# Third chunk's choice and places moved behind the fourth chunk's attend, with unread products on TensorE

### Which function is being tuned?

```python
q, k, v = heads(layernorm(x) @ Wq.T + bq), heads(ctx @ Wk.T + bk), heads(ctx @ Wv.T + bv)
attn = softmax(where(mask == 0, -1e9, q @ k.T / sqrt(16)))        # 16 heads of 16
x = x + tanh(g_xattn) * ((attn @ v) @ Wo.T + bo)
xf = layernorm(x).reshape(2048, 256)
probs = softmax(xf @ Wg)                                          # 8 experts
topv, topi = top_k(probs, 2); gates = topv / sum(topv)
pos = running count of the expert over all tokens, in token order; keep = pos < 538
h = gelu(rows_of_expert @ W1 + b1); y = h @ W2 + b2               # 256 -> 1024 -> 256
x = x + tanh(g_ffn) * sum over the 2 choices of gate * keep * y[dest]
```

### What does the change do?

`choose` of the third chunk (c = 2) no longer runs in the fourth chunk's pair 6, but on VectorE right behind the fourth chunk's attend. Its product for the places moves on TensorE behind the fourth chunk's product with Wo and writes a bank of its own; its `place` runs in the fourth chunk's second norm, between the statistics and the wait for GpSimd's reciprocal root. GpSimd does that root first, then the third chunk's dispatch, then the fourth's. Three groups of products whose result nobody reads are added on TensorE: 10 at the end of the attention, 18 behind the place product, and 16 between the landing of the last store and the first expert's rows.

```diff
@@ -62,6 +62,8 @@
 def post_uses(c, j):
     steps = {1: [("at", c, 0), ("at", c, 1)], 2: [("wo", c, 0), ("wo", c, 1)],
              4: [("x2t", c, 0), ("x2t", c, 1)], 5: [("lg", c)], 7: [("pos", c)]}
+    if c == NCH - 2:
+        del steps[7]
     if j is None:
         return [u for s in sorted(steps) for u in steps[s]]
     return steps.get(j, [])
@@ -218,6 +220,7 @@
         s_qh, s_ql, s_qout, s_qin = sem("s_qh"), sem("s_ql"), sem("s_qout"), sem("s_qin")
         s_mp, s_m0, s_mrep = sem("s_mp"), sem("s_m0"), sem("s_mrep")
         full = sems("misc_full", 2)
+        s_pos = sem("s_pos")
         s_vf, s_pmk = sem("s_vf"), sem("s_pmk")
         mx_full, mx_free = sems("mx_full", 2), sems("mx_free", 2)
         pre_full, pre_free = sems("pre_full", PRE), sems("pre_free", PRE)
@@ -254,6 +257,10 @@
                     "m": (s_m0, c + 1), "mt": (s_mt, 3 * c + k + 1), "at": (s_att, KD * c + k + 1), "wo": (s_x2, 2 * c + k + 1),
                     "x2t": (s_x2t, KD * c + k + 1), "lg": (s_lg, c + 1), "pos": (s_pmk, c + 1)}[kind]
 
+        def positions_bank():
+
+            return ps[:, MX[0], :]
+
         def bank(name):
             return ps[:, MISC[turns[name][0]], :]
 
@@ -480,17 +487,17 @@
                         pool.dma_start(rows[e * CAP:(e + 1) * CAP, :], a["empty"]).then_inc(s_empty, 16)
                 if c == 1:
                     pool.dma_start(a["out"][TOK:TOK + CAP, :], a["empty"][:, 0:D]).then_inc(s_dump, 16)
-                if c >= 1:
+                if 1 <= c < NCH - 1:
                     dispatch(c - 1, range(1))
                 if c + 2 < NCH:
                     rsqrt(c + 2, ve, rstd, s_ve, s_rstd)
-                if c >= 1:
+                if 1 <= c < NCH - 1:
                     dispatch(c - 1, range(1, QT))
-                    if c + 1 < NCH:
-                        ids(c + 1)
+                    ids(c + 1)
                 if c + 2 < NCH:
                     add_bias(c + 2)
             rsqrt(NCH - 1, ve2, rstd2, s_ve2, s_rstd2)
+            dispatch(NCH - 2, range(QT))
             dispatch(NCH - 1, range(QT))
 
 
@@ -614,7 +621,7 @@
                             turn("xt", xt, s_xt, c + 1, [(s_ql, 2 * (c + 1))])
                         if j == 1:
                             q_high(c + 1)
-                    if c >= 1:
+                    if c >= 1 and not (c == NCH - 1 and j == 7):
                         post(c - 1, j)
                     if j == 7 and c + 1 < NCH:
                         m_rows(c + 1)
@@ -622,6 +629,8 @@
                         pv_out(c, j - 1)
                 pv_out(c, PAIRS - 1)
             for j in range(PAIRS):
+                if j == 2:
+                    gate_exp(NCH - 2)
                 post(NCH - 1, j)
 
 
@@ -698,7 +707,7 @@
             def lown(eng_out, full_):
                 return dve.tensor_tensor(eng_out, full_, hi(full_), ALU.subtract)
 
-            def norm(c, src, st, mvt, vet, rs, out, s_v_, s_r, s_out):
+            def norm(c, src, st, mvt, vet, rs, out, s_v_, s_r, s_out, between=None):
 
                 for i in range(QT):
                     mark(dve.bn_stats(st[:, i, :], src(i)))
@@ -707,6 +716,8 @@
                     mark(dve.bn_aggr(mvt[:, i, :], st[:, i, :]))
                 settle()
                 dve.tensor_scalar(vet[:].unsqueeze(2), mvt[:, :, 1:2], EPS, None, ALU.add).then_inc(s_v_, 1)
+                if between is not None:
+                    between()
                 dve.wait_ge(s_r, c + 1)
                 for i in range(QT):
                     dve.tensor_scalar(out(i), src(i), mvt[:, i, 0:1], rs[:, i:i + 1], ALU.subtract,
@@ -792,7 +803,7 @@
                 if c >= 2:
                     dve.wait_ge(s_disp, 16 * 2 * QT * (c - 1))
                 norm(c, lambda i: x2[:, i, :], st62, mv2, ve2, rstd2, lambda i: xs[:, c % 2, i, 0:D],
-                     s_ve2, s_rstd2, s_xs)
+                     s_ve2, s_rstd2, s_xs, place_waiting if c == NCH - 1 else None)
 
             def choose(c):
 
@@ -819,8 +830,11 @@
 
             def place(c):
 
-                wait_full(dve, ("pos", c))
-                pos = bank(("pos", c))[:, 0:QT * E].unsqueeze(1).to_broadcast([P, 2, QT * E])
+                if c == NCH - 2:
+                    dve.wait_ge(s_pos, 1)
+                else:
+                    wait_full(dve, ("pos", c))
+                pos = (positions_bank() if c == NCH - 2 else bank(("pos", c)))[:, 0:QT * E].unsqueeze(1).to_broadcast([P, 2, QT * E])
                 dve.tensor_tensor(pmk[:].rearrange("p k t e -> p k (t e)"), pos,
                                   m12[:].rearrange("p k t e -> p k (t e)"), ALU.mult).then_inc(s_pmk, 1)
                 dve.wait_ge(s_pmk, c + 1)
@@ -842,15 +856,19 @@
                 settle()
                 dve.tensor_copy(w[:, :, D + 3], s12[:, 0, :]).then_inc(s_dst, 1)
 
+            def place_waiting():
+
+                place(NCH - 2)
+
             def post(c, j):
                 if j == 0:
                     attend(c)
                 if j == 2:
                     residual(c)
                     norm_x2(c)
-                if j == 6:
+                if j == 6 and c != NCH - 2:
                     choose(c)
-                if j == 7:
+                if j == 7 and c != NCH - 2:
                     place(c)
 
             def own_values(b):
@@ -920,6 +938,8 @@
                     norm_x(c + 2)
             for j in range(PAIRS):
                 post(NCH - 1, j)
+                if j == 0:
+                    choose(NCH - 2)
 
 
             def weight_part(par, g):
@@ -1056,6 +1076,11 @@
                         pe.wait_ge(pre_free[g], u // PRE)
                     row_products(0, j, i, 2 * g)
                     row_products(0, j, i + 1, 2 * g + 1).then_inc(pre_full[g], 1)
+
+            def keep_clock(n):
+
+                for _ in range(n):
+                    pe.matmul(ps[:, MX[1], :], idb[:], qhl[:, 0, 0, :], start=True, stop=True)
 
             def score_rows(c, js, tiles=range(QT)):
 
@@ -1138,10 +1163,13 @@
                     finish(("lg", c), mm)
                 if j == 7:
                     pe.wait_ge(s_m12, c + 1)
-                    o = begin(("pos", c))[:, 0:QT * E]
+                    o = (positions_bank() if c == NCH - 2 else begin(("pos", c)))[:, 0:QT * E]
                     pe.matmul(o, trib[:], msum[:].rearrange("p t e -> p (t e)"), start=True, stop=False)
                     mm = pe.matmul(o, onesb[:], mcum[:].rearrange("p t e -> p (t e)"), start=False, stop=True)
-                    finish(("pos", c), mm)
+                    if c == NCH - 2:
+                        mm.then_inc(s_pos, 1)
+                    else:
+                        finish(("pos", c), mm)
 
             def own_values(b):
                 for t in range(3):
@@ -1211,8 +1239,13 @@
                     if j >= 1 and not (c + 1 < NCH and 3 <= j <= 6):
                         values(c, j - 1)
                 values(c, PAIRS - 1)
+            keep_clock(10)
             for j in range(PAIRS):
                 post(NCH - 1, j)
+                if j == 2:
+                    post(NCH - 2, 7)
+                if j == 2:
+                    keep_clock(18)
 
 
             def turn_rows(it, par):
@@ -1273,6 +1306,8 @@
                         mm = pe.matmul(o, hlo, wh, start=False, stop=(m == HM - 1))
                     mm.then_inc(y_full[b], 1)
 
+            pe.wait_ge(s_disp, 16 * 2 * NT)
+            keep_clock(16)
             turn_rows(0, 0)
 
             def expert(it, par, last=False):
```

### What does the profiler show before the change?

One profiled execution on the slowest core, in us unless ns is written; L12 is line 12 of the kernel. 1 busy time (PEld: TensorE's weight loads), 2 busy tenths in 40 slices (PEclk: granted clock), 3 DMA queues, 4 the chain that ended last, 5 costly groups with the idle time before them and its releaser, 6 DMA issues.

```text
span 534.3 us, 8724 instructions
## 1 busy us (share of the span) xinstructions
PE 417.7 (78%) x3360; PEld 325.8 (61%) x3360; DVE 335.6 (63%) x810; ACT 159.2 (30%) x343; POOL 154.5 (29%) x127
## 2 busy tenths in 40 slices
PE   3667888689669795973540499999999999999890
PEld 2333554455456464762430379797979797979790
DVE  2648688978885878848344147484848474848420
ACT  2202524533334232652010160606060606060500
POOL 5203300410045000702406005252525252525242
PEclk9967979999959887886655599999999999999996
DMA  8492416062623200200202302727272727261221
GB/s 232 117 202 96 126 58 243 17 182 76 249 64 115 59 1 17 101 21 22 99 0 80 105 22 27 210 29 222 26 217 28 215 26 215 25 173 22 24 26 17
DMA packets 45603, 50.83 MB, mean 95 GB/s; under 512 B 10520, under 2 KB 42014, under 8 KB 45336
## 3 DMA queue, kind: packets, MB, share of 16 engines
q1 hardware_dynamic: 26000, 28.98, 18.3%
q0 software_dynamic: 14480, 15.30, 13.3%
q10 hardware_dynamic: 5088, 6.07, 3.5%
HBM read 36.20 MB, written 18.20 MB: 102 GB/s over the span
## 4 chain that ended last, share of the span: by engine, by line
PE 55%; DVE 14%; DMA 8%; POOL 8%; issue 7%; ACT 2%; SPq 1%; POOLq 1%; ACTq 1%; DVEq 0%
PE ps L1251 9%; PE ps L1252 9%; PE ps L1271 7%; PE ps L1273 7%; PE ps L1272 6%; POOL expert_rows L448 6%; PE ps L1047 4%; DVE pl L699 4%; DMA qs<-q_high 3%; PE ps L1031 3%; PE ps L1048 3%; DMA q_low<-qhl 2%; PE ps L1025 2%; DVE nm L732 2%; PE ps L1093 1%
## 5 line engine op out<-in xcount | busy, mean ns | idle before, releaser
L1273 PE MATMUL ps<-w,p 128*108 128x256 bf16 (+1 forms) x320 | 88.1, 275 | 0.0
L659 ACT ACTIVATE x<-ps,b1c 128x270 f32<-128x270 f32 x112 | 48.2, 482 | 129.3 <-PE ps L1251 129.2
L1271 PE MATMUL ps<-w,x 128*108 128x256 bf16 (+1 forms) x280 | 77.3, 276 | 1.8 <-DVE p L699 1.7
L1272 PE MATMUL ps<-qs,x 128*108 128x256 bf16 (+1 forms) x280 | 75.7, 270 | 0.0
L699 DVE TENSOR_TENSOR p<-x 128x538 bf16<-128x538 f32 x56 | 40.3, 720 | 48.7 <-ACT x L659 48.7
L1251 PE MATMUL ps<-ks,w 128*128 128x270 bf16 x256 | 68.2, 285 | 1.9 <-DVE ks L699 1.9
L1252 PE MATMUL ps<-ks,w 128*128 128x268 bf16 x256 | 67.2, 285 | 0.0
L506 POOL DMA_INDIRECT out_y<-ou,idt x20 | 40.5, 2025 | 81.1 <-DVE ou L986 62.0
L699 DVE TENSOR_TENSOR pl<-p 103x1536 bf16<-103x1536 f32 x32 | 56.8, 1777 | 9.5 <-ACT p L561 9.5
L448 POOL DMA_INDIRECT expert_rows<-xs,dsti x32 | 34.1, 1066 | 93.5 <-DVE xs L843 85.1
L506 POOL DMA_INDIRECT out_y<-xs,idt x20 | 40.2, 2010 | 71.5 <-DVE xs L986 63.8
(11 more groups left out here) (142 smaller groups left out, 751.1 us busy)
## 6 DMA issues: line engine op xcount, KB each, us to landing
w<-in_W SPq DMA_DIRECT2D x12, 1024.0 KB, 6.8
expert_rows<-in_empty POOLq DMA_DIRECT2D x8, 546.4 KB, 4.7
w<-in_W ACTq DMA_DIRECT2D x4, 1024.0 KB, 7.6
xgbuf<-expert_rows SPq DMA_DIRECT2D x8, 438.8 KB
x<-in_x SPq DMA_DIRECT2D x4, 512.0 KB, 6.1
qs<-q_high SPq DMA_DIRECT2D x8, 256.0 KB, 4.4
out_y<-x SPq DMA_DIRECT2D x4, 512.0 KB, 3.3
qs<-q_low SPq DMA_DIRECT2D x4, 256.0 KB, 4.5
```

Source lines behind the costliest of these rows:

```text
L659: act.activation(hrow(m)[:, w], ps[:, H_BANK[b], 0:(CA if ch == 0 else CB)], ACT.Gelu_apprx_tanh, bias=b1c[:, par, m:m + 1]).then_inc(h_fr ...
L1271: pe.matmul(o, hh, wh, start=(m == 0), stop=False)
L1272: pe.matmul(o, hh, wl, start=False, stop=False)
L1273: mm = pe.matmul(o, hlo, wh, start=False, stop=(m == HM - 1))
```

### What were the times without the change?

| what | value |
|---|---|
| time, median of 3 runs | 537.32 us (537.29 to 539.5) |
| the profiled execution: time, span | 536.15 us, 534.3 us |
| TensorE busy, mean granted clock | 417.7 us (78%), 0.873 |
| VectorE, ScalarE, GpSimd busy | 335.6, 159.2, 154.5 us |
| third chunk's choose; its place (VectorE) | 241.98 to 245.68; 247.31 to 250.02 us |
| third chunk's dispatch (GpSimd) | 250.31 to 260.22 us |
| fourth chunk's attend (VectorE) | 249.93 to 252.93 us |
| its transposes before Wo (TensorE) | start 252.98, 1.97 us for 8 |
| its residual's second half, statistics (VectorE) | 262.33 to 265.14 us |
| its scaled rows (VectorE) | 266.30 to 267.68 us |
| its transposes, its logits (TensorE) | start 267.74, 1.97 us for 8; start 270.39, 3.58 us for 16 |
| its choose and place (VectorE) | 274.24 to 281.01 us |
| its last store landed; first expert's rows read back | 293.08; 299.44 us |
| first expert's first product; its eight steps done | 303.62; about 317.85 us |
| products of 128 x 512 bf16 at granted clock 1.0 | one each 0.22 us |

### What happened to the run time?

Change in run time: -1.5%.

The changed kernel took 530.28 us (median of 4 runs, 528.79 to 531.26) against 537.46 us before (4 runs, 537.29 to 539.5). The ratio is 0.985 with a 95% interval of 0.9821 to 0.9879, so 6.5 to 9.6 us were gained. Each ratio in this document is taken over the runs outside the chip's occasional slower state, so it is not quite the ratio of the two medians.

A forecast was written before the change was run, and what follows sets the result against it. The bound between attention and experts was the fourth chunk's serial chain, with TensorE's clock at half as second part. 4.5 - 1.5 + 4.0 + 1 = 8 us, plus some 2 in the first expert, gave about 10: 527.5 us, range 524 to 532.

The forecast's parts named there:

- Attend starts 4.5 us earlier: Between attention and experts: without the third chunk's choose and place in front, attend starts near 245.4 us, 4.5 us gained.
- costs 1.5 us: Fourth chunk's second norm: the third chunk's place fills the 1.2 us wait for the root and costs 1.5 us.
- a toss-up for the clock: TensorE before the second transposes: 2.8 us idle after the 18 products, worth 0 or 2.6 us; 1 in the sum.
- bring 0.9 + 3.1 us: First transposes and Wo: ten unread products bridge attend, so both run at full clock, gaining 0.9 + 3.1 us.
- The 16 products bring 2 us: Before the first expert: products inside the 6.3 us read-back raise its clock, some 2 us net; at half clock 0.5 too long.
- The third chunk's dispatch is over before GpSimd has to start the fourth's: On GpSimd: the third dispatch, 10 us long, ends near 270 us, before the fourth needs the engine.
- The strongest way to the other side: Unread products never raise the clock and delay real work by 3 us: 539 us; chance of slower 0.03.

### Why the prediction came out right, and where its steps missed

The kernel went from 537.46 to 530.28 us, where 527.5 was forecast with a range of 524 to 532. The main cause is that TensorE's clock no longer stands at half between attention and experts, which is the work of the three groups of products whose result nobody reads. The new order of the third chunk's work is the smaller part. Both sizes are read from one trace of each kernel, two of the kernel before. From the last exponentials to the fourth chunk's first store, the two traces of before took 39.1 and 38.1 us, the changed kernel 31.7. The new order without the unread products took 35.6 us, the products without the new order 32.9. In the next stretch, to the first expert's last GELU, the figures are 36.6 and 36.0 before, 33.9 changed, 35.9 with the order alone and 34.0 with the products alone. The whole times show that both parts gain and that together they gain more (0.9912 and 0.9909 of the time alone, 0.985 together); which is the larger they do not show.

- *Attend starts 4.5 us earlier, since neither the third chunk's choose nor TensorE's wait for it stands in front of the last values.* Right: from the last exponentials to attend 7.71 us before, 3.30 after, so 4.4. Of the four other traces with the new order two have 3.3 us, and two 3.7, where the clock had fallen within the last values. The choose, now behind attend, ended 0.29 us before VectorE had its next work, so it hid as argued.
- *The third chunk's place, put into the norm's wait for GpSimd's root, costs 1.5 us.* Right as its own price, and too low as its whole one. The root was there at 260.29 us and the scaled rows started at 261.74, 1.45 later. But the same delay lengthened TensorE's idle time between the 18 products and the second transposes to 3.03 us. The next step carries that cost.
- *That idle time is a toss-up for the clock, worth 0 or 2.6 us, and 1 is put into the sum.* In the profiled execution it brought 1.0: the transposes ran at full clock (1.09 us, a gain of 0.9), and the logits at half for most of their time (3.44 us for 3.58 before). That the 1 was met is luck in part. In another trace with the same instructions and the same 3.03 us idle, the transposes took 1.92 us and the logits 3.58, a gain of nearly nothing. With 26 products in place of 18, TensorE was idle for 1.30 us and the logits took 2.16. Counted as price and clock together, the third chunk's place costs nearly 3 us where it is now, by the logits' 3.44 us against 1.95 with the products alone. So order and products together gain just 1.25 us over the products alone by these traces (0.2 by the other one with the same instructions), although attend starts 4.4 us earlier. No run put the place elsewhere, so the link from its delay to the idle time rests on the traces: 1.57 us idle at that point with the old order and the same 18 products, 3.03 with the new.
- *The ten products bridge attend and bring 0.9 + 3.1 us for transposes and Wo.* Right: 0.88 and 2.93 in the traces. The price of Wo before, 6.65 us, was read as all at half clock, but the clock rose 0.7 us before its end. Without the ten, the stretch took 34.8 us for 31.7, and Wo 6.0 us for 3.7. The ten do more than hold the clock: in two further traces with the new order it had fallen before they began, and with the old order too, and it was back at full within them.
- *The 16 products bring 2 us in the first expert and may stand 0.5 us in the way.* They brought 2.3 to 2.7 and delayed nothing, with 0.19 us to spare. They took 6.06 us and not 6.9, because the clock rose within them. TensorE then waited 0.83 us for ScalarE's table load and first GELUs, as argued.
- *The third chunk's dispatch is over before GpSimd has to start the fourth's.* Right: it ended at 272.0, the fourth chunk's places were ready at 275.9.
- *In all 10 us.* The local terms came out, the whole did not quite: 527.5 us was forecast, 530.28 measured. The profiled pair of before and after differs by 7.4 + 2.7 = 10.1 us in the two stretches. The fourth dispatch still started at 276.14 us, where near 273.5 was forecast: 2.3 us of that is the later start of the whole part, as the attention's last exponentials ended at 244.49 us and not at 242.22. With 0.5 us more behind the two stretches, the two profiled executions themselves differ by only 7.4 us (536.15 and 528.79). Against the mean of both traces of before the two stretches gained 9.4, and the median of the runs fell by 7.2 (interval 6.5 to 9.6). Only profiled executions have stage times, and the changed kernel's was the quickest of its four (528.79 us). A second trace with the same instructions took 1.1 us more in the first of the two stretches, by the toss-up above and later last values. That may be a part of the 1 to 2 us that are left; no trace of another run of the changed kernel shows it. The strongest way to the other side, 539 us because the unread products never raise the clock and only stand in the way, did not come about: the clock did rise in the products.

Sixteen products whose result nobody reads took the granted clock from 0.50 at 290 us to 1.00 before 294. The Trainium skill, page "TensorE: Matmul & The Clock Gate", section "What's actually happening", states that the default state is throttled and that activity releases the throttle. The traces agree.

With the order changed and no products, Wo still took 6.09 us. The section "HAM oscillation — how this bites in real kernels" of the same page of the Trainium skill names, for thin matmuls whose short groups wait for DMA in between, restructuring the loop so that TensorE stays warm as one of two remedies. Here the waits are for other engines, and reordering alone did not do it.

### What carries over to other kernels?

Where a serial stretch between two TensorE phases runs at half clock, price both remedies apart: closing a wait, and bridging it with products nobody reads. Here these cost nothing where they ended before the real operand arrived (0.19 us before it in the tightest place of the changed kernel). When work is moved into another engine's wait, look at what its length does to TensorE's idle time: here a delay of 1.45 us went with 1.3 us more for the logits by the clock, and with 2.2 us more for transposes and logits in another execution. Compare traces by stretches bounded by the same two events, not by absolute times, and take a second trace of the kernels when the stretches and the whole disagree: a stretch of unchanged code moved here by 1.1 us.

### What did the runs show of the hardware?

The clock's fall is not tied to the length of an idle time alone. Three traces have the same 3.03 us idle ahead of the second transposes, each after 18 products at full clock. In the changed kernel the eight transposes still ran in 1.09 us, and the granted clock fell only at 265.3 us, among the 16 narrow products of the logits. Without the first ten products it went the same way (transposes 1.10 us, logits 3.52). Without the last 16 the clock fell at 262.8 us, just as the transposes had begun, and they took 1.92 us. With the order alone it fell at 250.3 us, only 0.7 us after the last values had ended.

The experts' part is not equally long in every execution: 216.4 to 217.0 us in six of the eight traces, 221.2 and 221.5 in two. The waits of VectorE in the experts (engine, line, what was waited for: us in total, times, longest) show more waiting for output stores in a longer one. First the kernel with the unread products and the old order, with 221.2 us:

```profile
DVE wt L953 <- DMA out_y<-xs,idt: 6.4, 3, 3.7
...
DVE wt L953 <- DMA out_y<-ou,idt: 3.7, 3, 1.5
```

Then the changed kernel, with 217.0 us:

```profile
DVE wt L973 <- DMA out_y<-xs,idt: 1.3, 1, 1.3
DVE wt L973 <- DMA out_y<-ou,idt: 1.2, 2, 1.0
```

The other long one, the trace without the 16 products, waited 5.7 us for the same stores into `out_y` from `xs`. No run tested what makes these indirect stores land later; it was seen once with and once without the new order.
